# Sums of a norm and the order of products at the start of a 32-step recurrence, on eight cores

**Profile.** How to read it: one execution, slowest core, us unless ns; L and a number is a source line. 1 busy time by engine, 2 the same in 40 slices (tenths; PEclk the granted TensorE clock), 3 DMA queues, 4 the chain that set the end, 5 groups by cost and what they waited for, 6 DMA issues and landing times. The chain is left out here.

```text
span 747.7 us, 19527 instructions; the slowest of 8 cores (741.5 to 747.8 us)
## 1 busy us (share of the span) xinstructions
PE 680.9 (91%) x8180; PEld 370.7 (50%) x8180; DVE 518.2 (69%) x1015; ACT 382.1 (51%) x666; POOL 153.3 (20%) x138
## 2 busy tenths in 40 slices
PE   6989988999999999897779998999898899999997
PEld 4654333446665565554444454454443354555553
DVE  2478786758836557657896887888746578677665
ACT  2555334147779876577633454544465463333332
POOL 1001456692000000235171112111123100000000
PEclk9999998999999999999556999999989899999999
DMA  6450000000036850142660302100000000000000
GB/s 146 132 134 10 2 2 1 1 2 3 2 74 174 115 104 15 50 138 58 130 126 1 65 2 49 18 1 1 1 2 1 2 2 2 16 3 16 2 17 15
DMA packets 17606, 30.59 MB, mean 41 GB/s; under 512 B 5804, under 2 KB 7982, under 8 KB 17136
## 3 DMA queue, kind: packets, MB, share of 16 engines
q1 hardware_dynamic: 16944, 28.30, 17.5%
q10 hardware_dynamic: 576, 1.05, 0.4%
HBM read 24.67 MB, written 3.55 MB: 38 GB/s over the span
## 5 line engine op out<-in xcount | busy, mean ns | idle before, releaser
L1869 DVE TENSOR_REDUCE mx<-pair 114x1 f32<-114x456 f32 (+3 forms) x188 | 108.4, 606 | 25.5 <-PE pair L1708 12.4
L1850 ACT ACTIVATE prob<-pair 128x684 f32<-128x684 f32 (+5 forms) x144 | 82.2, 596 | 85.1 <-PE pair L1759 60.2
L850 ACT ACTIVATE gelu_out<-pair,b 128x514 f32<-128x514 f32 x128 | 84.6, 690 | 48.8 <-PE pair L681 48.8
L2150 ACT ACTIVATE ex_sl<-pair 128x514 f32<-128x514 f32 x88 | 52.7, 599 | 93.2 <-PE pair L2052 88.4
L2200 DVE TENSOR_TENSOR ex_hu<-ex_sl,pair 128x514 f32<-128x514 f32 x88 | 60.8, 691 | 38.7 <-PE pair L2052 36.4
L1705 PE MATMUL pair<-k_stack,q_stack 96*114 96x456 bf16 (+3 forms) x240 | 79.0, 365 | 7.6 <-DVE mx L1869 6.9
L681 PE MATMUL pair<-XN,w 64*64 64x257 f32 x1024 | 81.0, 385 | 0.5 <-ACT gelu_out L850 0.5
L2052 PE MATMUL pair<-HN,ex_w 64*64 64x257 f32 x896 | 71.2, 391 | 0.9 <-ACT ex_sl L2150 0.4
L1756 PE MATMUL pair<-q_stack,k_stack 98*128 98x342 bf16 (+8 forms) x288 | 62.0, 288 | 7.7 <-DVE XO L1414 3.1
L697 PE MATMUL pair<-gelu_out,w2c 64*64 64x257 f32 x896 | 68.2, 383 | 0.1
L2093 PE MATMUL pair<-ex_hu,ex_w 64*64 64x257 f32 x704 | 54.2, 379 | 4.0 <-DVE we L1389 3.4
(11 more groups left out here) (271 smaller groups left out, 1254.1 us busy)
## 6 DMA issues: line engine op xcount, KB each, us to landing
gelu_out<-in_patches SPq DMA_DIRECT2D x15, 393.5 KB
XO<-sel_rows SPq DMA_DIRECT2D x40, 128.5 KB, 4.0
silu_sel_hid<-sel_rows SPq DMA_DIRECT2D x24, 128.5 KB, 4.2
q_stack<-parts_d SPq DMA_DIRECT2D x24, 128.5 KB, 5.4
parts_d<-part SPq DMA_DIRECT2D x12, 192.8 KB, 6.2
ex_w<-in_ex_w SPq DMA_DIRECT2D x2, 704.0 KB, 7.2
XN<-XN SPq DMA_DIRECT2D x8, 128.5 KB, 2.3
out<-ex_out ACTq DMA_DIRECT2D x4, 257.0 KB, 2.6
```

Source lines behind the costliest of these rows:

```text
L850: nc.scalar.activation(gelu_out[:, x % 2, m, q, :, :], S[(4 * x + k) % 2][:, :, 0:CH], ACT.Gelu_apprx_tanh, bias=b1[:, m:m + 1]).then_inc( ...
L1850: nc.scalar.activation(prob[(u // 2) % 3][0:m, 2 * kv:2 * kv + 2, 0:w], ps[n % 2][0:m, :, 0:w], ACT.Exp, scale=0.25).then_inc(expd, 1)
L1869: nc.vector.tensor_reduce(out, places[(NU * x + n) % len(places)][0:TB, 0:nh * w].rearrange("p (h n) -> p h n", h=nh), axis=AX.X, op=ALU.m ...
L2150: nc.scalar.activation(sl[n % 2][:], place("g", n)[:, :, 0:CH], ACT.Silu).then_inc(silu_done, 1)
```

**Old kernel.**

| what | value |
|---|---|
| time, median of 3 runs | 750.16 us (748.39 to 751.36) |
| the profiled execution's own time | 749.95 us |
| span of the core shown (core 5, the slowest) | 747.7 us |
| spans of the eight cores | 741.5 to 747.8 us |
| mean granted TensorE clock by core | 0.948 to 0.963 |
| busy: PE, PEld, DVE, ACT, POOL | 680.9, 370.7, 518.2, 382.1, 153.3 us |

**Reference program.**

```python
h = h + _L0_ffn_ref(_layernorm(h, axis=-1), ...)
h = h + _L1_attn_ref(_layernorm(h, axis=-1), ...)   # the third norm, and the recurrence
h = h + _L1_ffn_ref(_layernorm(h, axis=-1), ...)

# _L1_attn_ref
xp = jnp.einsum('tbi,hi->tbh', x_in, W_ih) + b_ih + b_hh
def step(h, xp_t):
    h_new = jnp.tanh(xp_t + h @ W_hh.T)
    return (h_new, h_new)
_, hiddens = jax.lax.scan(step, h0, xp)
```

**Patch.** Four things are changed. Call 5 of `sums` leaves the end of the feed-forward loop (step 30) and call 7 its last step; both are now made in two halves (q = 0 and q = 1) around the first input products, and before spread 2 and in step 1. Call 6 is cut into halves in step 2. In steps 0 to 3 both state products and then the spreading for two steps ahead are issued ahead of the input products of the next step, where they had alternated with the input products and the spreading had come last. VectorE's reading of the second group's sums ("w") and first root step move from behind scaling 2 to behind scaling 3, and root step 3 from behind scaling 5 to behind scaling 6. ScalarE's first tanh waits for 4 calls of `sums`, not 7, and the hidden states of early steps use images' slots 4 and 5, not 3 and 4.

```diff
-SUM_AT = {21: (3,), 22: (0,), 24: (1,), 25: (2,), 30: (4, 5)}
+SUM_AT = {21: (3,), 22: (0,), 24: (1,), 25: (2,), 30: (4,)}
-ROOT_LAST = {2: ("w", 0), 5: (3,), 8: (6,), 9: (7, 8), 10: (9, 10)}
+ROOT_LAST = {3: ("w", 0), 6: (3,), 8: (6,), 9: (7, 8), 10: (9, 10)}
-        hidden = [XN[:, NX + i % 2 if i < FIRST else 14 + i - FIRST, :, :] for i in range(B)]
+        hidden = [XN[:, BO + i % 2 if i < FIRST else 14 + i - FIRST, :, :] for i in range(B)]
-        def sums(pe, k, n):
+        def sums(pe, k, n, halves=(0, 1)):
...
-            for q in range(2):
+            for q in halves:
                 for j in range(TILES_):
...
-            last.then_inc(summed[n], 1)
+            if 1 in halves:
+                last.then_inc(summed[n], 1)
...
                 down(x, 0, 1)
-                if x == B - 1:
-                    sums(pe, 7, 2)
                 pe.wait_ge(gelu_done, 4 * x + 4)
...
+            sums(pe, 5, 2, (0,))
             for q in range(2):
                 from_x(0, q)
+            sums(pe, 5, 2, (1,))
             spread_it(pe, 1, 2, 1 + BO)
+            sums(pe, 7, 2, (0,))
             for i in range(B):
-                for q in range(2):
-                    if i >= 1:
+                if i <= ALONE - LEAD:
+                    for q in range(2):
+                        if i >= 1:
+                            from_h(i, q)
+                    if i == 1:
+                        sums(pe, 7, 2, (1,))
+                    elif i == 2:
+                        sums(pe, 6, 2, (0,))
+                    spread_it(pe, i + 2, 2, i + 2 + BO)
+                    for q in range(2):
+                        from_x(i + 1, q)
+                    if i == 2:
+                        sums(pe, 6, 2, (1,))
+                else:
+                    for q in range(2):
                         from_h(i, q)
-                    if i + 1 < B:
-                        from_x(i + 1, q)
-                if i == 1:
-                    sums(pe, 6, 2)
-                if i <= ALONE - LEAD:
-                    spread_it(pe, i + 2, 2, i + 2 + BO)
+                        if i + 1 < B:
+                            from_x(i + 1, q)
                 if ALONE - LEAD <= i < B - LEAD:
                     spread_it(pe, i + LEAD, 2, (i + LEAD + BO) % B)
...
-            act.wait_ge(summed[2], 7)
+            act.wait_ge(summed[2], GROUP // TILES_)
```

**After the run.** The kernel needs nearly the same time, 0.34% more.

| | before | changed |
|---|---|---|
| median of the first comparison | 750.73 us (6 runs) | 753.75 us (6 runs) |
| ratio to before, 95% interval | | 1.0034 (1.0019 to 1.005) |
| second and third comparison, chips 1 and 8 | 750.51 and 751.6 us | 750.12 and 751.65 us |
| their ratios | | 0.9999 (0.9988 to 1.0009), 1.0011 (0.9993 to 1.003) |
| profiled execution, its slowest span | 749.95, 747.8 us | 754.0, 751.7 us |

The forecast was 746.6 us. In no comparison did the time fall by more than its interval; in the first, whose chip is not on record, the ratio rose by a third of a per cent. The medians count every execution, while the ratios leave out those in which cores ran at a lower granted clock than the rest, like the one of 767.59 us in the first comparison (0.917 and 0.923 on two cores).

What follows compares the result with a forecast made beforehand. The bound was 3.9 us of idle TensorE in the first steps plus some drains. About 4.2 us won at step 5, less up to 0.6 us for root steps, was taken as 3.6 us: 746.6 us, range 744.4 to 749.4.

Steps and rivals of the forecast that it cites:

- The first scaling about 2.0 us earlier: Start of the recurrence: with third parts finished at 291.92, the first scaling comes at 292.4 instead of 294.41 us.
- The sums come back as halves of some 0.5 us in gaps: First steps, TensorE: the 2.0 us of sums are not saved but return as halves of some 0.5 us.
- Scalings 2 and 3 at 1.3 to 1.6 us apart: First steps: spreading ahead of the input products brings these scalings to about 1.3 to 1.6 us apart.
- the ring: First steps: scaling on VectorE, input products, spreading, next scaling; said to set the pace at about 2.1 us a turn.
- VectorE reads the sums at 300.2 us, the next input products at 302.2: Behind scaling 3: reading waits for call 6 until 300.2 (was 301.51), scaling 4 at 301.2, input products 302.2 (was 305.40).
- 3.2 us earlier: Input products after scaling 4: expected at 302.2 us, against 305.40 in the kernel before.
- 4.2 us at step 5: Lead expected at step 5: 3.2 us plus another 1 us or so from spreading already ahead of the input products.
- Later root steps cost up to 0.6 us: After the first steps: later root steps wait for GpSimd, giving back up to 0.6 us.
- What is won reaches the end: Back part: follows from the recurrence without a fixed date, so the expected 3.6 us gain reaches the end.
- The way to the other side: VectorE held behind call 6, split products overlapping worse, clock falling sooner in the back part: about 752 us; slower, chance 0.04.

**Why the prediction was wrong.**

It forecast 746.6 us, a gain of 3.6 us, with a chance of 0.50 for a change within 0.5% and 0.04 for a loss beyond that. Measured were 753.75 against 750.73 us (ratio 1.0034, 1.0019 to 1.005) and, in two later comparisons on chips 1 and 8, ratios of 0.9999 and 1.0011. The kernel before against itself gave 1.0013 (0.9988 to 1.0037).

**The main cause** for the missing gain is that the lead of 1.8 us with which the recurrence now starts is spent within four steps on the half calls of the sums. Of the 0.9 us that step 5 still has, 0.2 us are left at step 10, and they are outweighed in some cores by a stop of TensorE. The first is shown by the changed kernel with its three calls whole again: its tanh of step 5 came at 15.9 us after the last GELU, where the changed kernel's comes at 18.5 and the kernel before's at 19.4, and step 30 at 48.7 instead of 51.3 us (before 51.5).

Point by point:

- *The first scaling about 2.0 us earlier, because half of 1.95 us and 1.08 us of sums leave TensorE's path.* That held: the first scaling came at 292.4 us on the time scale of the kernel before, as forecast, and the first tanh moved from 6.3 to 4.5 us.
- *The sums come back as halves of some 0.5 us in gaps.* This is the step that failed. It counted only the matmuls. A half call takes 0.96 us of TensorE's queue of weight loads, which is idle for 0.39 us ahead and 0.41 us behind, at the change between 64*64 and 128*32 tiles. Two halves take 1.92 us, a whole call 1.39 us, which makes 1.6 us for the three; with the three calls whole step 5 came 2.6 us earlier, while VectorE's wait for the sums fell from 3.35 to 1.6 us. The gaps stood in the profile before, at the whole calls. With the halves in them, steps 2, 3 and 4 come 2.6, 3.4 and 3.0 us after the one before.
- *Scalings 2 and 3 at 1.3 to 1.6 us apart, as spreading leaves the ring.* Scaling 2 came 1.28 us behind scaling 1, but scaling 3, with a half call in between, 2.56 us behind scaling 2. The mechanism itself is real: with the old order of products put back and the halves kept, step 5 came 0.96 us later (one profiled execution).
- *VectorE reads the sums at 300.2 us, the next input products at 302.2.* They came at 303.3 and 305.2 on the time scale of the kernel before, after a wait of 3.35 us, for the same reason. So of "3.2 us earlier" 0.2 us was left, and of "4.2 us at step 5" 0.9 us. The forecast put 0.69 us between the reading and scaling 4 and yet wrote 301.2 for it; measured were 1.07 us, with the first root step in it, which agrees with the 301.2 and not with the 0.69.
- *Later root steps cost up to 0.6 us.* The right place; VectorE waited 0.93 us for GpSimd, and the lead fell from 0.9 us at step 8 to 0.7 at step 9 and 0.2 at step 10.
- *What is won reaches the end.* That held where there was a win: whole calls with a later weight load ended the recurrence 2.4 to 2.8 us earlier than the undisturbed cores of the kernel before, and the mean span fell from 745.3 to 742.9 us, ratio 0.9971 (0.9954 to 0.9989). The share of the later load in this was not measured by itself; in the kernel before it left the mean span as it was (744.1 against 744.0 us).
- *The way to the other side: VectorE held back by call 6, and the clock falling sooner in the back part, 752 us.* The first part of that happened (a wait of 3.35 us for the sums, before 2.21); the back part took 404.5 us on the median core, against 404.4, so it is not where time was lost.

**What the prediction did not have at all** is the stop at step 18. In 13 of 24 core traces of the changed kernel TensorE halts there for 0.2 to 2.9 us with no semaphore open, at the first state product of the step, until 1.2 to 1.6 us (in 12 of the 13) after a 16 KB packet of its own instructions has been read during the load of the expert weights. It happened whenever the read ended 34.2 us or more after the last GELU and never when it ended earlier. With the load of the expert weights issued 3.7 us later no core stopped there, and the ratio was 0.9984 (0.9972 to 0.9995) where the unaltered kernel had 0.9999 beside it, with mean spans of 743.7 and 744.4 us. The average stop over the 24 is 0.7 us (sum 16.9), and the metric takes the slowest core: in the first trace core 4, with a stop of 2.1 us, was the slowest. The kernel before did not stop in 16 core traces with the same load. Instead TensorE's granted clock fell to 0.50 in its first steps on some cores, in 4 of 24 core traces (two of them with a later load), which cost 1.0 or 2.6 us, on average 0.4 us (8.8 over 24); the changed kernel, busier there, never lost the clock at that place. So by the traces a mean core of the changed kernel gains 0.2, loses 0.7 and is spared 0.4 us: 0.1 us slower. In the two later comparisons its mean span was 744.4 us against 744.5 and 745.9 against 745.3; both fit within their scatter.

**What stays open.** 0.1 us on a mean core does not make 1.0034. In the first profiled execution the slowest core took 3.9 us longer than the slowest core before. Of this 1.9 us lie in the recurrence, where it stopped for 2.1 us; 1.0 us lies ahead of the last GELU and 1.0 us behind the recurrence. Whether the stops were larger or more frequent in all six runs of that comparison no trace tells. The loss did not show on chips 1 and 8, and the interval of the kernel before against itself, on chip 8, reaches 1.0037, so chance is not ruled out. Nor does a trace show why the packet is read later in the changed kernel (28.6 to 35.8 us) than in the kernel before (28.7 to 32.2 on cores with the full clock): its request is not recorded.

**What to carry to other kernels.**

Work moved into the gaps of a busy engine should be priced with the gaps it makes itself: on TensorE a short call in another tile shape left the queue of weight loads idle for 0.8 us beside its 0.16 us of loads. It is better moved whole, or next to another call of its shape, as where two whole calls stood together and took 1.95 us. A large load issued in the middle of a long unrolled program may hold back an engine's own instructions; compare all cores, and look for a wait of "issue" that differs from core to core. And a gain of a few tenths of a microsecond in a program of 750 us is below what a handful of runs on one chip can tell.

**What was not expected of the hardware.**

- Instruction packets can come late behind the kernel's transfers: a 16 KB packet took 0.9 to 1.8 us to read, but its read began as late as 35.8 us after the last GELU with 2.5 MB of weights in the queues, and at 29.0 to 32.0 us where that load was issued 3.7 us later. TensorE, where it had stopped, went on 1.2 to 1.6 us after the end of the read.
- Cores running the changed kernel agreed to 0.03 us for 17 steps in three traces and then parted by up to 2.9 us, without any data between them.
- TensorE's granted clock fell to 0.50 for 3.4 or 6.8 us in some cores in the kernel before, in one of them behind a stretch with 1.46 us busy in 2 us; a program order that kept it busier (14.74 against 12.07 us in the same 16 us) had no such fall in 40 core traces.
